# Turned probabilities, values and turned outputs kept in 32 bits in two attentions of a fused kernel

**Profile.** One profiled execution on the slowest core, in us unless ns is written; L12 is line 12 of the kernel. 1 busy time (PEld: TensorE's weight loads), 2 busy tenths in 40 slices (PEclk: granted clock), 3 DMA queues, 4 the chain that ended last, 5 costly groups with the idle time before them and its releaser, 6 DMA issues.

```text
span 505.8 us, 13009 instructions
## 1 busy us (share of the span) xinstructions
PE 382.7 (76%) x4474; PEld 269.6 (53%) x4474; DVE 353.4 (70%) x1023; ACT 267.1 (53%) x593; POOL 267.3 (53%) x342
## 2 busy tenths in 40 slices
PE   5678888887579997999595999887531698888830
PEld 3444666565246653665362666565421487777630
DVE  6775777886877785778544588887653498788706
ACT  3464667665255553565364678665311365555504
POOL 7941466775565564556580244386757035555640
PEclk9896788887599998999977599887555599999965
DMA  7296960000002110110013000010001222222127
GB/s 195 50 279 197 382 225 3 1 3 2 1 1 72 56 43 1 41 43 1 5 19 56 9 3 3 1 35 24 27 33 55 70 66 82 70 74 67 42 52 232
DMA packets 30837, 33.15 MB, mean 66 GB/s; under 512 B 3908, under 2 KB 22606, under 8 KB 30776
## 3 DMA queue, kind: packets, MB, share of 16 engines
q1 hardware_dynamic: 27692, 26.11, 17.9%
q0 software_dynamic: 2496, 5.18, 3.0%
q10 hardware_dynamic: 588, 1.05, 0.6%
HBM read 15.22 MB, written 15.01 MB: 60 GB/s over the span
## 4 chain that ended last, share of the span: by engine, by line
PE 43%; issue 17%; DVE 17%; POOL 8%; ACT 7%; DMA 3%; SPq 2%; another core or an unknown queue 1%; POOLq 0%; DVEq 0%; ACTq 0%
PE ps L1244 8%; PE ps L1246 8%; PE ps L1245 7%; PE ps L1330 5%; POOL area L725 5%; PE ps L1406 4%; DVE area L923 2%; PE ps L1361 2%; ACT vals L405 2%; PE ps L1288 1%; PE ps L1306 1%; DMA x_res<-in_x 1%; PE ps L1355 1%; DVE area L899 1%; SPq L357 1%
## 5 line engine op out<-in xcount | busy, mean ns | idle before, releaser
L725 POOL TENSOR_TENSOR area<-area 128x512 f16<-128x512 f32 x44 | 50.9, 1158 | 42.8 <-ACT area L528 42.8
L743 POOL DMA_INDIRECT expert_sums<-area x46 | 45.9, 999 | 51.2 <-ACT area L549 32.4
L1244 PE MATMUL ps<-area,w 128*128 128x512 f16 (+1 forms) x180 | 60.9, 338 | 10.5 <-DVE area L1129 6.6
L1244 PE MATMUL ps<-w,area 128*128 128x128 f16 (+1 forms) x360 | 65.2, 222 | 2.4 <-POOL area L725 1.9
L1246 PE MATMUL ps<-w,area 128*128 128x128 f16 (+1 forms) x360 | 65.2, 222 | 1.1 <-issue 1.1
L1245 PE MATMUL ps<-w,area 128*128 128x128 f16 (+1 forms) x360 | 65.2, 222 | 0.0
L1245 PE MATMUL ps<-area,w 128*128 128x512 f16 (+1 forms) x180 | 60.6, 336 | 2.8 <-issue 2.8
L1246 PE MATMUL ps<-area,w 128*128 128x512 f16 (+1 forms) x180 | 60.7, 337 | 1.2 <-DVE area L1185 1.0
L923 DVE TENSOR_REDUCE area<-ps 128x8 f32<-128x512 f32 x64 | 41.2, 685 | 19.3 <-PE ps L1406 19.2
L1330 PE MATMUL ps<-ident,area 128*128 128x128 f32 x256 | 49.2, 352 | 0.2 <-ACT area L455 0.2
L522 ACT ACTIVATE area<-ps 128x512 f32<-128x512 f32 x44 | 26.0, 597 | 38.7 <-PE ps L1541 38.1
(11 more groups left out here) (227 smaller groups left out, 1077.2 us busy)
## 6 DMA issues: line engine op xcount, KB each, us to landing
sorted_rows<-filler_rows SPq DMA_DIRECT2D x16, 528.0 KB, 6.2
w_stage<-in_L_ffn_W SPq DMA_DIRECT2D x8, 512.0 KB, 4.0
w<-sorted_rows SPq DMA_DIRECT2D x23, 132.0 KB
keys<-area SPq DMA_DIRECT2D x32, 48.0 KB
area<-in_ctx SPq DMA_DIRECT2D x4, 256.0 KB, 3.7
x_res<-in_x SPq DMA_DIRECT2D x4, 256.0 KB, 5.7
keys<-expert_sums SPq DMA_DIRECT2D x4, 256.0 KB, 5.5
keys<-expert_sums ACTq DMA_DIRECT2D x4, 256.0 KB, 6.3
```

The costliest lines, as they stand in the source:

```text
L725: nc.gpsimd.tensor_tensor(hid[:, k % 4, 1, :], gated[:, k % 4, :], hid[:, k % 4, 0, :], ALU.subtract).then_inc(q["lo"], 1)
L743: nc.gpsimd.indirect_dma_start(out=expert_sums, out_offset=bass.IndirectOffsetOnAxis(ap=to_row[:, j, h:h + 1], axis=0), in_=ys[:, j % 4, h ...
L1244: pe.matmul(dst, lhs[0], rhs[0], start=start, stop=False, **kw)
```

**Old kernel.**

| what | value |
|---|---|
| median of 3 runs (lowest to highest) | 506.93 us (505.63 to 507.73) |
| the profiled execution's own time; its span | 507.73 us; 505.8 us |
| busy: TensorE, VectorE, ScalarE, GpSimd | 382.7, 353.4, 267.1, 267.3 us |
| attention steps: GpSimd's remainder of half a tile (L680) | 1155 ns each |
| ScalarE's further copy of that half (L459) | 627 ns |
| VectorE's remainder of the turned outputs (L911) | 292 ns |
| ScalarE's upper parts of half a tile (L435, L439) | 578 and 588 ns |
| eight transposes (L1330) on the chain of waits, from 102.97 us | 1.78 us |
| TensorE idle before the turn of the outputs (L1355), for VectorE's L888, at 110.35 us | 0.95 us |
| ahead of the second attention: values' upper part (ScalarE L405), remainder (VectorE L841), four each per group | 432 and 443 ns |

**Task.**

```python
Q = (layernorm(x) @ Wq.T + bq)   # and K, V of ctx; split in 16 heads of 8
scores = einsum("bhqd,bhkd->bhqk", Q, K) / sqrt(8)
probs = softmax(scores)
out = einsum("bhqk,bhkd->bhqd", probs, V)
x = x + out @ Wo.T + bo
x = x + experts(layernorm(x))    # 8 experts, 2 per token
```

**Modification.** Probabilities, values and turned outputs are copied out of the accumulators in 32 bits and multiplied so, each with one matmul. The output weights are kept in 32 bits beside their split form. Nothing is subtracted for these; scores, keys and the experts keep their split.

```diff
-        vals_flat = sb("vals", [P, 2 * TILES * PER_TILE * PAIRS * 2 * VW], F16)
+        vals_flat = sb("vals", [P, TILES * PER_TILE * PAIRS * 2 * VW], F32)
-        pT = carve([2, 2, PAIRS, P], F16)
-        p_f = carve([2, 4 * P], F32)
+        pT = carve([2, PAIRS, P], F32)
-        oT = carve([2, 2, P], F16)
+        oT = carve([2, P], F32)
...
+                nc.scalar.activation(wo32[:, l, :], ps[:, 6, 3 * P:4 * P], ACT.Copy, scale=ASCALE).then_inc(s["wt_hi"], 1)
...
-                for h2 in range(2):
-                    hi, lo, f = value_parts(j, h2)
-                    nc.scalar.activation(hi, f, ACT.Copy).then_inc(KV["v_hi"], 1)
+                to, f = value_parts(j, 0)
+                nc.scalar.activation(to, f, ACT.Copy).then_inc(KV["v_a"], 1)
...
-                    if alive(t + 1):
-                        positive_wait(act, q["p_lop"], T)
-                        nc.scalar.activation(p_f[:, (t + 1) % 2, :], ps[:, 5, :], ACT.Copy).then_inc(q["p_f"], 1)
...
-                        nc.gpsimd.tensor_tensor(pT[:, (t + 1) % 2, 1, 4:8, :].rearrange("p a b -> p (a b)"), p_f[:, (t + 1) % 2, :],
-                                                pT[:, (t + 1) % 2, 0, 4:8, :].rearrange("p a b -> p (a b)"), ALU.subtract).then_inc(q["p_lop"], 1)
...
-                for h2 in range(2):
-                    dve.wait_ge(KV["v_hi"], 4 * GROUPS * l + 2 * j + h2 + 1)
-                    hi, lo, f = value_parts(j, h2)
-                    nc.vector.tensor_tensor(lo, f, hi, ALU.subtract).then_inc(KV["v_lo"], 1)
+                dve.wait_ge(KV["v_ps"], 2 * GROUPS * l + j + 1)
+                to, f = value_parts(j, 1)
+                nc.vector.tensor_copy(to, f).then_inc(KV["v_d"], 1)
...
-                        nc.vector.tensor_tensor(pT[:, (t + 1) % 2, 1, 0:4, :].rearrange("p a b -> p (a b)"), ps[:, 4, :],
-                                                pT[:, (t + 1) % 2, 0, 0:4, :].rearrange("p a b -> p (a b)"), ALU.subtract).then_inc(q["p_lo"], 1)
...
-                        nc.vector.tensor_tensor(oT[:, u, 1, :], ps[:, 7, 0:P], oT[:, u, 0, :], ALU.subtract).then_inc(q["ot_lo"], 1)
...
-                            positive_wait(pe, (q["p_lo"], q["p_f"])[h], T + 1)
+                            positive_wait(pe, q["pt"], 2 * T + 1 + h)
...
-                        three(dst, (oT[:, (t - 1) % 2, 0, :], oT[:, (t - 1) % 2, 1, :]), W(l, "o"), stop=False)
+                        pe.matmul(dst, oT[:, (t - 1) % 2, :], wo32[:, l, :], start=True, stop=False)
...
-                        pe.wait_ge(q["p_hi"], 2 * T + 2)
-                        pe.wait_ge(q["p_lo"], T + 1)
-                        pe.wait_ge(q["p_lop"], T + 1)
+                        pe.wait_ge(q["pt"], 2 * T + 2)
...
-                            mm = three(ps[:, 6, n * w:(n + 1) * w].rearrange("p (b v) -> p b v", b=PER_TILE), (pT[:, t % 2, 0, n, :], pT[:, t % 2, 1, n, :]),
-                                       [vals[:, i, t, :, n, :, :].rearrange("p b h v -> p b (h v)") for i in range(2)])
+                            mm = pe.matmul(ps[:, 6, n * w:(n + 1) * w].rearrange("p (b v) -> p b v", b=PER_TILE), pT[:, t % 2, n, :],
+                                           vals[:, t, :, n, :, :].rearrange("p b h v -> p b (h v)"), start=True, stop=True)
```

More of the change, by code:

```diff
@@ L112, in build @@
         wq32 = sb("wq32", [P, 2, P], F32)
+        wo32 = sb("wo32", [P, 2, P], F32)
         identb = sb("identb", [P, P], BF16)
@@ L134, in build @@
         q_T = sb("q_T", [P, 2, tokens], F16)
-        vals_flat = sb("vals", [P, 2 * TILES * PER_TILE * PAIRS * 2 * VW], F16)
-        vals = vals_flat[:, :].rearrange("p (i t b a h v) -> p i t b a h v", i=2, t=TILES, b=PER_TILE, a=PAIRS, h=2)
+        vals_flat = sb("vals", [P, TILES * PER_TILE * PAIRS * 2 * VW], F32)
+        vals = vals_flat[:, :].rearrange("p (t b a h v) -> p t b a h v", t=TILES, b=PER_TILE, a=PAIRS, h=2)
         w0_flat = sb("w0", [P, 3 * 2 * HID0], F16)
@@ L180, in build @@
         o_n = carve([2, P], F32)
-        oT = carve([2, 2, P], F16)
-        ones_raw = p_f[:, 0, 0:HALF // 2].bitcast(F16)
+        oT = carve([2, P], F32)
+        ones_raw = carve([HALF], F16)
         xT32 = carve([2, GT], F32)
@@ L238, in build @@
                  "small_hi small_lo zero st agg ag rs out_d ch0_in ch_in0 ch_in1 ch_hi ch_lo init bv bo_ps bo b2")
-        KV = sems("k_ps k_hi k_lo v_ps v_hi v_lo kd0 kd1 xh xt_ps xt q_ps q_hi q_lo", "_kv")
-        A = sems("s_half s_ps mx mh ml mt_ps mt fold ex p_ps p_hi p_f p_lo p_lop o_ps rd on ot_ps ot_hi ot_lo y_ps res", "_a")
+        KV = sems("k_ps k_hi k_lo v_ps v_a v_d kd0 kd1 xh xt_ps xt q_ps q_hi q_lo", "_kv")
+        A = sems("s_half s_ps mx mh ml mt_ps mt fold ex p_ps pt o_ps rd on ot_ps ot y_ps res", "_a")
         F = [sems("xh xt_ps xt_hi lg_ps lg top idx ex pr up act hi lo down "
@@ L279, in value_parts @@
             f = ps[rows, 4 + j % 2, :].rearrange("p (s a h v) -> p s a h v", s=4, h=2, v=HD)[:, :, :, h2, :]
-            hi, lo = (vals[rows, c, 2 * j:2 * j + 2, :, :, h2, 0:HD].rearrange("p t b a v -> p (t b) a v") for c in range(2))
-            return hi, lo, f
+            return vals[rows, 2 * j:2 * j + 2, :, :, h2, 0:HD].rearrange("p t b a v -> p (t b) a v"), f
         block = ctx.enter_context(nc.Block())
@@ L398, in keys_high, with values_first @@
                                      bias=bias16[:, 3 * l + 1:3 * l + 2]).then_inc(KV["k_hi"], 1)
-            def values_high(l, j):
+            def values_first(l, j):
                 act.wait_ge(KV["v_ps"], 2 * GROUPS * l + j + 1)
-                for h2 in range(2):
-                    hi, lo, f = value_parts(j, h2)
-                    nc.scalar.activation(hi, f, ACT.Copy).then_inc(KV["v_hi"], 1)
+                to, f = value_parts(j, 0)
+                nc.scalar.activation(to, f, ACT.Copy).then_inc(KV["v_a"], 1)
             def turned_queries(l, g):
@@ L434, in step @@
                         positive_wait(act, q["o_ps"], T)
-                        nc.scalar.activation(pT[:, (t + 1) % 2, 0, 0:4, :], ps[:, 4, :].rearrange("p (a b) -> p a b", a=4),
-                                             ACT.Copy).then_inc(q["p_hi"], 1)
+                        nc.scalar.activation(pT[:, (t + 1) % 2, 0:4, :], ps[:, 4, :].rearrange("p (a b) -> p a b", a=4),
+                                             ACT.Copy).then_inc(q["pt"], 1)
                     if alive(t + 1):
                         act.wait_ge(q["p_ps"], 2 * T + 4)
-                        nc.scalar.activation(pT[:, (t + 1) % 2, 0, 4:8, :], ps[:, 5, :].rearrange("p (a b) -> p a b", a=4),
-                                             ACT.Copy).then_inc(q["p_hi"], 1)
+                        nc.scalar.activation(pT[:, (t + 1) % 2, 4:8, :], ps[:, 5, :].rearrange("p (a b) -> p a b", a=4),
+                                             ACT.Copy).then_inc(q["pt"], 1)
                     if alive(t + 2):
@@ L447, in step @@
                         positive_wait(act, q["y_ps"], T - 2)
-                        nc.scalar.activation(oT[:, (t - 1) % 2, 0, :], ps[:, 7, 0:P], ACT.Copy).then_inc(q["ot_hi"], 1)
+                        nc.scalar.activation(oT[:, (t - 1) % 2, :], ps[:, 7, 0:P], ACT.Copy).then_inc(q["ot"], 1)
                     if l == 1 and alive(t - 3):
@@ L597, in _ @@
                 keys_high(0, g)
-                values_high(0, 2 * g)
-                values_high(0, 2 * g + 1)
+                values_first(0, 2 * g)
+                values_first(0, 2 * g + 1)
                 turned_queries(0, g)
@@ L610, in _ @@
                 keys_high(1, g)
-                values_high(1, 2 * g)
-                values_high(1, 2 * g + 1)
+                values_first(1, 2 * g)
+                values_first(1, 2 * g + 1)
                 if g == 0:
@@ L773, in weights_low @@
             def weights_low(l):
-                dve.wait_ge(s["wt_hi"], 2 * l + 2)
+                dve.wait_ge(s["wt_hi"], 3 * l + 3)
                 nc.vector.scalar_tensor_tensor(wT[:, 1, 4 * l + 1:4 * l + 4, :].rearrange("p a b -> p (a b)"), ps[:, 6, P:4 * P], ASCALE,
@@ L817, in constant_parts @@
                     r = slice(64 * h2, 64 * h2 + 64)
-                    nc.vector.memset(vals[r, 0, :, :, :, h2, HD:VW].rearrange("p t b a o -> p (t b a) o"), 1.0).then_inc(s["ones"], 1)
+                    nc.vector.memset(vals[r, :, :, :, h2, HD:VW].rearrange("p t b a o -> p (t b a) o"), 1.0).then_inc(s["ones"], 1)
                 nc.vector.tensor_copy(ident16[:, :], ident[:, :])
@@ L834, in keys_low, with values_second @@
                                                ALU.add, ALU.subtract).then_inc(KV["k_lo"], 1)
-            def values_low(l, j):
-                for h2 in range(2):
-                    dve.wait_ge(KV["v_hi"], 4 * GROUPS * l + 2 * j + h2 + 1)
-                    hi, lo, f = value_parts(j, h2)
-                    nc.vector.tensor_tensor(lo, f, hi, ALU.subtract).then_inc(KV["v_lo"], 1)
+            def values_second(l, j):
+                if l == 0 and j == 0:
```

(28 more changed lines are left out.)

**Estimate beforehand.** It took TensorE's work plus one wait to set the attention step: 3 and 7 us more over 16 steps each, plus 2 us for the clock, less 4 to 6 us, net about 6 us slower: 513 us, range 500 to 527.

**Effect.** Run time went up by 9.3%.

| | before | after |
|---|---|---|
| median of 12 runs each (lowest to highest) | 506.43 us (504.00 to 510.22) | 595.91 us (551.74 to 606.88) |
| ratio, the runs near the fastest of each | 1 | 1.093, 95% interval 1.086 to 1.100 |
| the profiled execution: time, span, mean granted clock | 507.73, 505.8 us, 0.837 | 588.77, 586.8 us, 0.741 |
| busy: TensorE, VectorE, ScalarE, GpSimd | 382.7, 353.4, 267.1, 267.3 us | 486.2, 317.6, 248.2, 232.9 us |

The ratio counts only runs near the kernel's own fastest, while the median of all twelve is 1.177 times that of before; on one core this spread belongs to the kernel, as its time goes with its mean granted clock from run to run: 551.74 us at 0.810, 555.93 at 0.801, 566.87 at 0.782, 588.77 at 0.741, 606.88 at 0.715. The profile is of the run at 0.741.

The account below looks back on a forecast made before the run.

Parts of the forecast that it names:

- the sixteen 32-bit instructions: Products with the values, per attention step: eight 32-bit matmuls of two instructions each take 1.9 us, 1.3 us more TensorE.
- a step would take 5.2 us in the first attention and 5.45 in the second at full clock: Attention steps: TensorE's starts of 4.7 and 4.95 us plus some 0.5 us idle give 5.2 and 5.45 for 5.0.
- 3 and 7 us for 16 steps each: Two attentions: the longer steps at full clock add 3 us in the first and 7 us in the second.
- All its terms together: Whole kernel: step growth, clock allowance and the time taken back net about 6 us slower, 513 us.
- The step that failed is the clock's: TensorE's clock: a busier TensorE may keep it up where it fell in layer 0; 2 us added where it falls nevertheless.
- The price at the lower clock: Where the clock falls nevertheless, the longer products cost more: 2 us added in all.
- The four to six us taken back ahead of the attentions: Ahead of each attention: ScalarE and VectorE lose two of four value passes per group, saving 4 to 6 us over eight groups.
- The rival way to the other side: Attention steps: VectorE's chain sets them, 0.98 us leaves, steady clock shortens transposes; 4.7 us steps, 496 us; chance of faster 0.24.

**Why the prediction was wrong.**

The main cause of the outcome is TensorE's clock. Before, it was at 1.2 GHz ahead of the first attention and in its first steps, and then for about a third of the time (granted 0.83 from 80 to 100 us); after, nearly the whole first attention ran there, at 8.63 us a step, where a kernel with the same 32-bit products took 5.23 to 5.25 us at 2.4 GHz. With 16-bit products of equal length in place of the 32-bit ones, and all else on the other engines as after, the clock stayed up through most of the loops and the kernel took 527.54 us, against 595.91 us for the change and 505.60 us for before. So of the median's loss of some 90 us about 22 are the longer products, net of what the other engines saved, and about 68 go with the clock. The fastest run of the change, 551.74 us, had the highest mean clock of its twelve, 0.810 against 0.865 and more for the equal-length kernel, and is 24 us above it: in that run the clock costs about as much as the length.

- That the sixteen 32-bit instructions last 1.9 us at full clock, estimated from a 32-bit matmul of the experts' gate, was right in kind and slightly long: 1.76 us. Their weight loads are recorded at 192 ns at full clock where the half-width ones take 96. The Trainium skill's TensorE: Matmul & The Clock Gate, Weight-path perf modes — Fast Weight Load (FWL) and DoubleRow, says that the fast weight load is used for 128 weights and not for FP32; the recorded loads agree. That the loads are what makes the products dear is not shown by itself.
- That a step would take 5.2 us in the first attention and 5.45 in the second at full clock was right for kernels that had that clock: 5.22 us in the first and 5.43 between regular steps of the second with the equally long 16-bit products. Against before, 13 steps of the first attention grew by 2.2 us there and 15 of the second by 12.1 us, where the prediction had 3 and 7 us for 16 steps each. All its terms together come to 6 to 8 us, of which it took the low end.
- The step that failed is the clock's: the prediction reasoned that a busier TensorE may keep the clock up, and added 2 us for where it fell nevertheless. The runs put some 68 us there. The fault was to take TensorE's busy time as what the clock follows. In the kernel after TensorE is recorded busy 19.99 of 20 us and granted 0.50; in the kernel before, 17.09 of 20 us (80 to 100 us) and granted 0.83. With the 16-bit products of equal length it was busy 18.59 and 18.23 of 20 us and granted 1.00, so for these the reasoning held. The warning was in the profile of before: both attentions began with TensorE busy 5.00 of 5 us at a granted clock of 0.50 (45 to 50 us and 280 to 285 us), and the prediction passed over it. The Trainium skill's TensorE: Matmul & The Clock Gate, What's actually happening, has the throttled state as the default, with activity releasing it; here what a record counts as busy did not release it. The Trainium skill's Trainium Kernel Development and Optimization, Performance Expectations, warns of the same number for another purpose: matmul busy time is "a bad metric for how close a kernel is to roofline".
- The price at the lower clock was also taken too low. There the sixteen 32-bit instructions take 3.38 us instead of 1.76, while the 24 half-width ones that they replace went from about 0.6 to 0.73 us. Of the 3.4 us that a step loses to the clock 1.6 us are these products and the rest is TensorE's other work, with all of its waits gone.
- The four to six us taken back ahead of the attentions did not arrive. The groups of 512 tokens did run faster, 4.51 us instead of 5.07 ahead of the first attention (from one query copy to the next), but its first finished tile came at 53.45 us instead of 53.27, and the way from the last tile of the first attention to the first of the second was 2.3 us longer (152.71 us instead of 150.45).
- The rival way to the other side, in which VectorE's chain leaves the path and the steps take 4.7 us, was tested by a kernel with one 16-bit product each, which has all the savings and none of the cost: 499.50 us. The removed subtractions and 16 of the 24 matmuls a step were worth some 6 us together. In the first attention the steps came out the rival's way: 13 took 57.0 us instead of 66.2, 4.4 us a step, and 60.0 us with the 32-bit output projection alone. How much of that is the shorter chain and how much the clock, 0.91 from 60 to 100 us in both of these kernels, is not taken apart. In the second, where VectorE was busy near 4.4 of 5 us, the regular steps stayed at 4.45 us and 15 steps took 80.4 us instead of 78.9, at a clock that was down to 0.68 from 300 to 340 us. VectorE's busy time overstated what hung on the subtractions there.

Left open: which property of the 32-bit products goes with the lower clock. The equal-length kernel differs from the change in the type of the products, in their number (72 matmuls for 16 instructions, all of 36 columns) and in the length of the recorded weight loads, and no run takes these apart. Open too is why the change's runs differ among themselves by 55 us. None of the profiled executions of the change or of its half with the products alone was one of its fastest, so that the clock of the fastest stood up longer is read from the mean clocks only. The split between length and clock compares medians of different sets of runs, so it holds to a few us.

**What to carry to other kernels.**

Before small products are put in 32 bits on an engine that sets the pace, price them at both clock levels, by the distance between starts, and take the lower level as a full rival with its own time: here 5.2 against 8.6 us a step, with products of 1.76 against 3.38 us where the half-width ones took 0.6 against 0.73. A TensorE that is recorded busy is no promise of the higher clock; look in the profile of before for a stretch that is busy throughout and granted 0.5. Where a change has parts, run the parts: the 32-bit output projection alone took 1.1% off the kernel before, which the loss of the other part hid.

**What the runs showed of the hardware.**

- TensorE stayed at 1.2 GHz for over 100 us with hardly a gap in its record (busy 19.98 or 19.99 of 20 us in each of four stretches from 60 to 140 us), with sixteen 32-bit instructions of 36 columns in every round of 8.63 us. In the kernel whose output projection is split again, the loop of the second attention ran at 2.4 GHz for more than 20 us of one execution (granted 0.93 to 1.00 from 355 to 380 us) and fell back to 0.50.
- Products of 36 columns felt the clock by their form: sixteen 32-bit instructions took 1.76 us at full and 3.38 us at the lower clock, 24 half-width ones about 0.6 and 0.73 us.
- Adding work made a kernel faster: from a median of 630.56 to one of 605.26 us with 16 more matmuls a step, at mean clocks of 0.72 and 0.80 in the profiled runs, though their ranges overlap.
- A kernel whose clock hangs between the levels spreads: 551.74 to 606.88 us over twelve runs, where the kernel with equally long 16-bit products stayed within 1.2 us over four.
